# Pass outputs 4 to 6 evicted by ScalarE and added to x by DMA, in a new order of jobs

### What is the reference?

```python
x = x + 0.5 * ffn(layernorm(x))     # passes 0 to 3, one for each sequence
x = x + attn(layernorm(x))          # mixers 0 to 3: rmsnorm, conv, silu, three projections, a scan, out projection
x = x + 0.5 * ffn(layernorm(x))     # passes 4 to 7
# ffn, for one of the 4 sequences: the mean of its 1024 tokens picks 2 of 8 experts
# y = sum over the 2 experts e of weight[e] * (gelu(h @ w1[e] + b1[e]) @ w2[e] + b2[e])
```

### Which lines change?

In passes 4, 5 and 6 ScalarE copies the sum out of PSUM into yt (y_ps with the coefficient as its scale in pass 4, aux_ps in 5 and 6), and GpSimd issues a DMA that adds yt to x. What waited for update_x of these passes waits for the eviction, or, where it needs x itself or yt, for the DMA. The same forms for the mixers are there and unused. All job places in AT are new.

```diff
+ADDED_PASSES = (4, 5, 6)
+ADDED_MIXERS = ()
...
     "pe": {
...
-        "y_turn_y": {5: 2206, 6: 2426, 7: 2600},
+        "y_turn_y": {5: 2145, 6: 2362, 7: 4722},
     "dve": {
...
-        "y_update": {0: 384, 1: 722, 2: 1028, 3: 1352, 4: 1668, 5: 2315, 6: 2515, 7: 2584},
+        "y_update": {0: 19, 1: 601, 2: 1022, 3: 1519, 7: 4788},
     "act": {
-        "c_split_rest": {0: 19, 1: 60},
+        "c_split_rest": {0: 54, 1: 98},
...
-        "f_tanh": {1: 340, 2: 746, 3: 933, 4: 1333, 5: 1616, 6: 1946, 7: 2180},
+        "f_tanh": {1: 244, 2: 613, 3: 961, 4: 1147, 5: 1557, 6: 1918, 7: 2180},
...
-        "m_dt": {0: 660, 1: 1020, 2: 1346, 3: 1730},
-        "m_residual": {0: 700, 1: 946, 2: 1426, 3: 1624},
-        "m_swap": {0: 733, 1: 1060, 2: 1413, 3: 1750},
+        "m_dt": {0: 674, 1: 1028, 2: 1357, 3: 1704},
+        "m_residual": {0: 552, 1: 998, 2: 1267, 3: 1464},
+        "m_swap": {0: 709, 1: 1041, 2: 1373, 3: 1764},
...
-        "y_out": {5: 1992, 6: 2310, 7: 2540},
+        "y_out": {5: 1982, 6: 2311, 7: 2508},
+        "y_evict": {4: 1666, 5: 2130, 6: 2377},
     "pool": {
...
+        "y_add": {4: 2193, 5: 3098, 6: 5151},
     "sp": {
...
-        "y_store": {4: 2250, 5: 2335, 6: 2535},
+        "y_store": {4: 1909, 5: 3941, 6: 4226},
...
+            def add_y(q):
+                pool.wait_ge(y_evicted, 2 * added_passes(q + 1))
+                if in_tokens(q):
+                    pool.wait_ge(bias_added, 16 * token_passes(q + 1))
+                pool.dma_start(xt[:, q % B, :, :].rearrange("p t d -> p (t d)"), yt[:, :],
+                               accum_op=ALU.add).then_inc(y_added, 16)
...
             def pass_out(q):
...
+                if added_passes(q):
+                    act.wait_ge(y_added, 16 * added_passes(q))
...
+            def evict_y(q):
+                act.wait_ge(coef_ready, TOP * (q + 1))
+                if added_passes(q):
+                    act.wait_ge(y_added, 16 * added_passes(q))
+                for half in range(2):
+                    cols = slice(half * HALF, (half + 1) * HALF)
+                    if not in_tokens(q):
+                        act.wait_ge(y_turned, 2 * turned_passes(q) + 1 + half)
+                        nc.scalar.activation(yt[:, cols], aux_ps[:, cols], ACT.Copy).then_inc(y_evicted, 1)
+                        continue
+                    if half == 0:
+                        act.wait_ge(y_head_done, token_passes(q + 1))
+                    else:
+                        act.wait_ge(hid_used, SLOTS * (q + 1))
+                    nc.scalar.activation(yt[:, cols], y_ps[:, cols], ACT.Copy,
+                                         scale=coef[:, q % 2, 0:1]).then_inc(y_evicted, 1)
```

More of the change, by code:

```diff
@@ L50 @@
     "pe": {
[L51 to L58, removed]
@@ L59 @@
-        "y_turn_y": {5: 2206, 6: 2426, 7: 2600},
+        "f_norm": {1: 187, 2: 430, 3: 796, 4: 1146, 5: 1528, 6: 1852, 7: 2168},
+        "f_route": {1: 203, 2: 565, 3: 926, 4: 1167, 5: 1550, 6: 1891, 7: 2186},
+        "m_norm": {0: 488, 1: 826, 2: 1188, 3: 1483},
+        "m_dt": {0: 678, 1: 1035, 2: 1355, 3: 1721},
+        "m_v": {0: 719, 1: 1077, 2: 1396, 3: 1789},
+        "m_gate": {0: 917, 1: 1249, 2: 1576, 3: 1927},
+        "m_heads": {0: 941, 1: 1296, 2: 1666, 3: 2048},
+        "m_out": {0: 963, 1: 1315, 2: 1688, 3: 2075},
@@ L60 @@
+        "y_turn_y": {5: 2145, 6: 2362, 7: 4722},
     },
     "dve": {
[L62 to L76, removed]
[3 rows of a table removed]
-        "m_silu": {0: 611, 1: 998, 2: 1329, 3: 1658},
@@ L81 @@
[L81 to L94, removed]
-        "y_update": {0: 384, 1: 722, 2: 1028, 3: 1352, 4: 1668, 5: 2315, 6: 2515, 7: 2584},
+        "c_split_rest": {0: 1, 1: 5},
@@ new lines @@
+        "c_proj": {0: 3},
+        "c_pre_lo": {0: 7, 1: 10, 2: 12, 3: 14, 4: 15, 5: 128, 6: 132, 7: 249},
+        "c_mixer": {0: 17},
+        "f_stats": {1: 2, 2: 13, 3: 72, 4: 977, 5: 1541, 6: 1919, 7: 2493},
+        "f_normalise": {1: 6, 2: 16, 3: 371, 4: 1144, 5: 1640, 6: 1969, 7: 2506},
+        "f_scale_w2": {0: 4, 1: 305, 2: 757, 3: 1123, 4: 1479, 5: 1899, 6: 2423, 7: 3136},
+        "f_split_z": {1: 9, 2: 224, 3: 847, 4: 1338, 5: 1676, 6: 2085, 7: 2940},
+        "f_route": {1: 8, 2: 369, 3: 860, 4: 1304, 5: 1673, 6: 2027, 7: 2587},
@@ new lines @@
+        "f_split_w1": {1: 11},
+        "f_coef": {1: 18, 2: 583, 3: 1057, 4: 1467, 5: 1732, 6: 2270, 7: 2636},
+        "f_bias": {5: 2246, 6: 2483, 7: 3129},
+        "m_stats": {0: 20, 1: 626, 2: 1118, 3: 1531},
+        "m_normalise": {0: 135, 1: 725, 2: 1230, 3: 1553},
+        "m_clip": {0: 170, 1: 854, 2: 1413, 3: 1648},
[3 rows of a table added]
+        "m_silu": {0: 578, 1: 967, 2: 1493, 3: 1782},
+        "m_silu_lo": {0: 600, 1: 984, 2: 1504, 3: 1858},
+        "m_decay": {0: 628, 1: 1131, 2: 1585, 3: 1935},
@@ new lines @@
+        "m_dstep": {0: 744, 1: 1286, 2: 1660, 3: 2066},
+        "m_carry": {0: 684, 1: 1145, 2: 1611, 3: 1948},
+        "m_cos": {0: 648, 1: 1147, 2: 1602, 3: 1981},
+        "m_sin": {0: 724, 1: 1272, 2: 1643, 3: 1987},
+        "m_u": {0: 737, 1: 1318, 2: 1661, 3: 2026},
+        "m_u2": {0: 779, 1: 1376, 2: 1667, 3: 2281},
+        "m_scan": {0: 795, 1: 1410, 2: 1691, 3: 2356},
+        "m_scan2": {0: 858, 1: 1429, 2: 1742, 3: 2362},
+        "m_gated": {0: 939, 1: 1440, 2: 1843, 3: 2461},
@@ L96 @@
+        "m_add": {0: 974, 1: 1495, 2: 1873, 3: 2479},
+        "s_lo": {40: 1789, 41: 1909, 42: 1938, 44: 1990, 45: 2160, 46: 2355, 48: 2436, 49: 2474, 50: 2500, 51: 2505,
+            52: 2513, 53: 2648, 54: 2987, 55: 2996, 56: 3083, 57: 3171, 58: 3321, 59: 3379, 60: 4330},
+        "y_update": {0: 19, 1: 601, 2: 1022, 3: 1519, 7: 4788},
     },
     "act": {
-        "c_split_rest": {0: 19, 1: 60},
-        "c_pre_hi": {0: 170, 1: 180, 2: 190, 3: 300, 4: 413, 5: 448, 6: 456, 7: 464},
-        "c_proj_hi": {0: 290},
@@ L101 @@
-        "f_turn": {1: 220, 2: 426, 3: 820, 4: 1140, 5: 1506, 6: 1826, 7: 2150},
-        "f_split_w1": {1: 310},
-        "f_tanh": {1: 340, 2: 746, 3: 933, 4: 1333, 5: 1616, 6: 1946, 7: 2180},
[L104 to L108, removed]
-        "m_dt": {0: 660, 1: 1020, 2: 1346, 3: 1730},
@@ new lines @@
+        "c_pre_hi": {0: 163, 1: 164, 2: 171, 3: 275, 4: 283, 5: 315, 6: 390, 7: 409},
+        "c_proj_hi": {0: 265},
+        "f_turn": {1: 199, 2: 413, 3: 799, 4: 1142, 5: 1521, 6: 1851, 7: 2158},
+        "f_split_w1": {1: 222},
+        "f_tanh": {1: 244, 2: 613, 3: 961, 4: 1147, 5: 1557, 6: 1918, 7: 2180},
+        "f_split_w2": {5: 1673, 6: 1976, 7: 2307},
+        "m_scale": {0: 451, 1: 863, 2: 1183, 3: 1472},
+        "m_tap": {0: 508, 1: 886, 2: 1201, 3: 1504},
+        "m_silu": {0: 583, 1: 922, 2: 1287, 3: 1623},
@@ new lines @@
+        "m_silu_hi": {0: 617, 1: 986, 2: 1294, 3: 1670},
+        "m_dt": {0: 674, 1: 1028, 2: 1357, 3: 1704},
+        "m_residual": {0: 552, 1: 998, 2: 1267, 3: 1464},
+        "m_swap": {0: 709, 1: 1041, 2: 1373, 3: 1764},
+        "m_decay": {0: 826, 1: 1168, 2: 1546, 3: 1950},
+        "m_gate": {0: 912, 1: 1257, 2: 1625, 3: 1965},
+        "s_hi": {40: 1662, 41: 1696, 42: 1731, 44: 1804, 45: 1883, 46: 1888, 48: 1975, 49: 2005, 50: 2070, 51: 2106,
+            52: 2140, 53: 2190, 54: 2229, 55: 2271, 56: 2301, 57: 2365, 58: 2367, 59: 2417, 60: 2451},
@@ L117 @@
+        "y_out": {5: 1982, 6: 2311, 7: 2508},
+        "y_evict": {4: 1666, 5: 2130, 6: 2377},
+        "m_evict": {},
     },
     "pool": {
[L119 to L123, removed]
+        "f_rstd": {1: 1, 2: 199, 3: 535, 4: 1179, 5: 1835, 6: 2247, 7: 2920},
@@ L124 @@
+        "f_bias": {0: 2, 1: 227, 2: 921, 3: 1567, 4: 1971},
+        "m_rms": {0: 490, 1: 564, 2: 1272, 3: 1679},
+        "m_affine": {0: 527, 1: 855, 2: 1284, 3: 1691},
+        "m_carry": {0: 578, 1: 1286, 2: 2019, 3: 2828},
+        "y_add": {4: 2193, 5: 3098, 6: 5151},
+        "m_add": {},
     },
     "sp": {
-        "c_pre_out": {0: 342, 1: 349, 2: 374, 3: 385, 4: 497, 5: 503, 6: 509, 7: 565},
-        "f_load": {1: 310, 2: 601, 3: 966, 4: 1207, 5: 1572, 6: 1896, 7: 2206},
-        "y_store": {4: 2250, 5: 2335, 6: 2535},
+        "c_pre_out": {0: 2, 1: 3, 2: 4, 3: 5, 4: 151, 5: 190, 6: 561, 7: 714},
@@ L129 @@
+        "f_load": {1: 1, 2: 838, 3: 1092, 4: 1137, 5: 1711, 6: 2650, 7: 3537},
+        "y_store": {4: 1909, 5: 3941, 6: 4226},
     },
@@ L283, in macaron_kernel @@
         tail_up, x_final = sem("tail_up"), sem("x_final")
+        y_evicted, y_added, out_evicted, mix_added = sem("y_evicted"), sem("y_added"), sem("out_evicted"), sem("mix_added")
         y_head_done, bias_step, bias_added = sem("y_head_done"), sem("bias_step"), sem("bias_added")
@@ L321, in token_passes, with added_passes, updated_halves, added_mixers @@
             return sum(in_tokens(p) for p in range(q))
+        def added_passes(q):
+            return sum(p in ADDED_PASSES for p in range(q))
+        def updated_halves(q):
+            return 2 * sum(p not in ADDED_PASSES for p in range(q))
```

(74 more changed lines are left out.)

### What does the profiler show before the change?

The page is one execution under the profiler, slowest core; times in us unless marked ns, Lnnn a source line. Parts: engine busy times, 40 slices in busy tenths (PEclk is TensorE's granted clock), DMA queues, the critical chain, the costliest instruction groups (busy, mean ns, idle before and its releaser), DMA issues.

```text
span 257.3 us, 4589 instructions
## 1 busy us (share of the span) xinstructions
PE 250.5 (97%) x1530; PEld 217.0 (84%) x1530; DVE 211.1 (82%) x536; ACT 195.1 (76%) x236; POOL 82.8 (32%) x90
## 2 busy tenths in 40 slices
PE   7999999999999999999999999999999999999994
PEld 6889999998898879899879899888678687887894
DVE  4666578798589799999999999999999997675622
ACT  1364665866999877959848989999989957979550
POOL 5244207900029601886502947400306002000000
PEclk9999999999999999999999999999999999999999
DMA  6799559847000275521600700700006000670032
GB/s 161 239 281 325 83 151 316 208 168 255 12 3 1 28 127 195 60 25 36 234 0 0 85 0 0 248 0 0 0 8 243 0 0 3 181 210 17 0 84 83
DMA packets 21975, 26.18 MB, mean 102 GB/s; under 512 B 1280, under 2 KB 17152, under 8 KB 21952
## 3 DMA queue, kind: packets, MB, share of 16 engines
q1 hardware_dynamic: 15312, 22.39, 26.5%
q0 software_dynamic: 5280, 2.88, 9.3%
q10 hardware_dynamic: 1360, 0.62, 0.9%
HBM read 16.98 MB, written 6.29 MB: 90 GB/s over the span
## 4 chain that ended last, share of the span: by engine, by line
PE 92%; DMA 2%; ACT 2%; DVE 2%; issue 1%; SPq 0%; DVEq 0%; ACTq 0%
PE hid_ps L845 33%; PE y_ps L873 28%; PE y_ps L898 11%; PE aux_ps L984 6%; PE aux_ps L940 4%; PE aux_ps L1016 3%; PE aux_ps L1005 3%; PE y_ps L917 1%; PE aux_ps L965 1%; DMA xt<-x_dram 1%; ACT hid L639 1%; DMA m_tok<-wpack_dram 1%; ACT late L729 1%; PE y_ps L1028 1%; DVE f_stat L1097 1%
## 5 line engine op out<-in xcount | busy, mean ns | idle before, releaser
L845 PE MATMUL hid_ps<-z_hi,w_parts 128*128 128x512 f32 x256 | 84.0, 410 | 0.2 <-ACT w_parts L592 0.2
L873 PEld LDWEIGHTS y_ps<-w_sb,hid 128*128 128x128 f32 x640 | 77.1, 192 | 4.4 <-issue 1.3
L873 PE MATMUL y_ps<-w_sb,hid 128*128 128x128 f32 x640 | 78.2, 275 | 0.4 <-ACT hid L639 0.4
L639 ACT ACTIVATE hid<-hid_ps,w_sb 128x1024 f32<-128x1024 f32 x56 | 61.9, 1109 | 16.7 <-PE hid_ps L845 16.4
L845 PEld LDWEIGHTS hid_ps<-z_hi,w_parts 128*128 128x128 f32 x256 | 45.3, 189 | 9.3 <-issue 1.4
L845 PE MATMUL hid_ps<-z_lo,w_parts 128*128 128x512 f32 x128 | 40.1, 394 | 0.0
L1231 DVE TENSOR_TENSOR hid_lo<-hid,hid_hi 128x1024 fp32r<-128x1024 f32 x19 | 22.9, 1219 | 7.8 <-ACT hid_hi L646 7.8
L845 PEld LDWEIGHTS hid_ps<-z_lo,w_parts 128*128 128x128 f32 x128 | 24.1, 188 | 5.6
L646 ACT ACTIVATE hid_hi<-hid 128x1024 fp32r<-128x1024 f32 x19 | 19.6, 1055 | 1.3 <-PE y_ps L898 1.2
L486 POOL TENSOR_SCALAR bias_tok<-w_sb,coef 128x128 f32<-128x128 f32 x10 | 7.2, 728 | 39.3 <-DMA w_sb<-wpack_dram 25.4
L1118 DVE TENSOR_SCALAR f_tok<-xt,f_mv,f_rstd 128x128 f32<-128x128 f32 x64 | 17.7, 350 | 2.0 <-POOL f_rstd L464 1.9
(11 more groups left out here) (147 smaller groups left out, 460.5 us busy)
## 6 DMA issues: line engine op xcount, KB each, us to landing
w_parts<-w_split SPq DMA_DIRECT2D x12, 512.0 KB, 3.6
w_split<-mix_tmp SPq DMA_DIRECT2D x8, 512.0 KB, 4.8
w_sb<-wpack_dram SPq DMA_DIRECT2D x9, 322.5 KB, 3.9
xt<-bias_tok POOLq DMA_DIRECT2D x5, 512.0 KB, 6.8
late<-wpack_dram SPq DMA_DIRECT2D x2, 1024.0 KB, 7.1
w_sb<-wpack_dram SPq DMA_DIRECT2D x6, 258.5 KB, 4.5
xt<-x_dram SPq DMA_DIRECT2D x3, 512.0 KB, 8.5
out_dram<-xt SPq DMA_DIRECT2D x3, 512.0 KB, 3.2
```

Source lines behind the costliest of these rows:

```text
L639: nc.scalar.activation(hid[:, slot % HBUF, :], hid_ps[:, slot % 2, :], ACT.Gelu, bias=bias).then_inc(hid_ready, 1)
L845: last = nc.tensor.matmul(hid_ps[:, slot % 2, cols], w, z[:, q % 2, cols], start=first, stop=end)
L873: last = nc.tensor.matmul(y_ps[:, cols], hid[:, slot % HBUF, cols], w_sb[:, q % 2, k, W2_AT + f * P:W2_AT + (f + 1) * P], start=t == 0 and ...
```

### How long did it take before?

| | |
|---|---|
| time, median of 3 runs | 259.08 us (259.01 to 259.12) |
| span of the profiled execution | 257.3 us |
| TensorE busy | 250.5 us, 97% |
| VectorE busy | 211.1 us, 82% |
| ScalarE busy | 195.1 us, 76% |
| GpSimd busy | 82.8 us, 32% |
| chain that ended last | TensorE 92%, DMA 2%, ScalarE 2%, VectorE 2% |

### What was predicted before the run?

The prediction took TensorE to bound the kernel throughout. From 259.1 us it took 0.6 for an earlier Gelu at the head and 0.3 for stalls between 180 and 200 us: 258.2 us, 8 times in 10 between 257.0 and 260.7.

### What happened to the run time?

New time over old: 1.0034, so close to no change.

| | before | after |
|---|---|---|
| time, median of 5 runs | 259.08 us (259.00 to 259.45) | 260.14 us (259.47 to 260.43) |
| ratio, 95% interval | | 1.0034 (1.0021 to 1.0047) |
| span of the profiled execution | 257.3 us | 257.9 us |
| issue of the last store, in the span | 254.35 us | 255.29 us |
| TensorE / VectorE / ScalarE / GpSimd busy | 250.5 / 211.1 / 195.1 / 82.8 us | 251.0 / 208.5 / 199.0 / 81.2 us |

The kernel became slower by about 1.06 us. The spans differ by 0.6 us only, because they end 3.0 us after the last store's issue in one trace and 2.6 us after it in the other. The last store's issue is 0.94 us later, and this is the better measure of what the engines lost.

The account below looks back on a forecast made before the run.

Parts of the forecast that it names:

- TensorE bounds the kernel, and only its stalls count: Whole kernel: TensorE is busy from first slot to last, so taking three updates off VectorE saves nothing directly.
- The Gelu ahead of the split of the expert's tail: Kernel's head: first Gelu no longer queues behind the split; TensorE goes on at 14.2 and not 14.80, 0.6 us earlier.
- About half of the 0.56 us: Between 180 and 200 us: about half of the 0.56 us TensorE lost there goes, 0.3 us in the sum.
- The evictions balance on ScalarE: Passes 4 to 6: about 1.2 us more ScalarE work each, balanced by mixer 3's residual tiles moving earlier.
- The way to slower that the prediction named: Passes 4 and 5: ScalarE lacks slack, evictions of 1.2 us each reach TensorE, 260.9 us; chance of slower 0.25.
- The DMA is off the path: Accumulating DMA: only the store and yt's next use wait; a similar 512 KB one landed 6.8 us after issue.
- The sum, 259.1 - 0.6 - 0.3 = 258.2: Whole kernel: time before, less 0.6 us at the head and 0.3 between 180 and 200 us, gives 258.2 us.

### Why was the prediction wrong?

The main cause of the measured 1.06 us (259.08 to 260.14) is one place in the new order of VectorE's jobs. A second subtraction for hid_lo (a Gelu's output less its rounded part) stands ahead of the normalising of pass 7, and GpSimd's short f_ve (a constant added to the variances of the layer norm), on which the normalising depends, comes to an end only when VectorE's subtractions do: 2.27 us where it took 0.25. Between two points at which TensorE had done the same work in both kernels, 212 us and 223 us, the changed kernel's trace went from 0.20 us ahead to 1.00 us behind. With that one subtraction moved behind the normalising, and with evictions, DMAs and all other places as in the changed kernel, the kernel took 258.95 us, a ratio of 0.9997 (0.9988 to 1.0006) to the kernel before.

Point by point:

- TensorE bounds the kernel, and only its stalls count: right. VectorE lost 2.6 us of work and the time rose.
- The Gelu ahead of the split of the expert's tail wins 0.6 us at the head, kept to the end: right on what holds the Gelu up, mis-sized, and not kept. The first down-projection began 0.31 us earlier (14.80 to 14.49). The first up-projection ended later than the 12.8 estimated, and the Gelu could start only at 13.23. At 150 us, at equal work, TensorE was 0.27 us ahead, and losses behind that took more than this.
- About half of the 0.56 us that TensorE lost between 180 and 200 us goes: it went nearly whole (busy 19.44 to 19.97 us).
- The evictions balance on ScalarE thanks to the new order: so far as the runs tell, right, but the new order was needed. In the changed kernel TensorE, at equal work, won 0.79 us between 166 and 193 us, where pass 4 is evicted. In the old order the eviction of pass 4 alone took 259.78 us and those of passes 4, 5 and 6 took 260.74, against 258.99 and 259.09 before: 0.8 and 1.65 us more. The way to slower that the prediction named (evictions passing on to TensorE) is real in the old order and is not what happened in the changed kernel; that its 260.9 us lies close to the measured time is chance.
- The DMA is off the path, as only the store and the next use of yt wait for it: it held in the changed kernel, where the next copy into yt came late enough. In the old order with all three evictions that copy waited 1.82 us for it.
- The sum, 259.1 - 0.6 - 0.3 = 258.2: this step failed. It took the gains of the new order from two places, kept the head's to the end "because TensorE is full behind it", and so held all other places to be neutral. A full TensorE means only that nothing behind a place absorbs a loss. The sum had no term for new stalls in the other 200 us, though the diff set every place anew. There were two. At pass 7's normalising the turning of the eight tiles took 2.04 us and not 1.04, and moving one job gave back 1.2 us. Around pass 5's route matmul TensorE lost 0.86 us at equal work, 0.58 of it in one wait for ScalarE. That is ahead of the first eviction, so the order of jobs cost it and not the evictions, but which place does stays open. With pass 5's turned tiles put ahead of a Gelu on ScalarE, beside the move at pass 7, the kernel took 258.93 us, and with a projection on TensorE put behind the next down-projection as well 258.79, against 258.95 with the move at pass 7 alone: the wait went to the next place each time.

At equal work, from the start of the first up-projection to that of the last, the gains were 0.37 us at the head, 0.25 at a Gelu wait near 82 us that is gone and 0.79 between 166 and 193 us; the losses were 0.86 and 1.20 us and some 0.2 in small pieces that were not put down to a line. With the 0.07 us by which the first up-projection started later, that is the 0.94 us by which the last one did. No experiment put the evictions against VectorE's adding within the new order.

GpSimd's waiting fits what the Trainium skill says in "SBUF — State Buffer", section "Who interferes with whom": a VectorE instruction with two inputs in SBUF contends with a GpSimd instruction that reads SBUF, since its second input comes through a read interface that both share. The traces agree where the VectorE instruction started first: f_ve took 0.25 us with VectorE idle, 1.13 us beside one such subtraction and 2.27 us beside two, each time ending within 0.15 us of them, and at 148.68 us in the changed kernel 0.24 us beside a multiplication with one input in PSUM. Where GpSimd's power, which reads SBUF too, started first, neither was longer than usual (1.67 us, and 1.23 us for the subtraction).

### What carries over to other kernels?

When a change sets the order of many jobs anew, its named part is the smaller risk: look for every short job in a chain that a full engine waits for, and see what its engine shares with a neighbour in the new order. A wait inside a group of matmuls doesn't appear in a list of waits; compare the group's duration with that of its sisters. Moving work to an engine with some slack on average is free only where that engine has slack in that stretch, and a buffer that a DMA reads stays taken until it has landed.

### What did the runs show of the hardware?

- A GpSimd instruction on 128x8 elements (f_ve) stayed held through two VectorE subtractions run back to back (2.27 us, kernel after): it did not get in between them. In another run of the same two subtractions it got in after the first (1.13 us), and the power that follows (f_rstd), started beside the second, took 2.48 us and not 1.67.
- The other way round nothing was held: in the kernel before, a subtraction that started 0.15 us after GpSimd's power took 1.23 us, its usual time, and the power its usual 1.67.
- An accumulating DMA of 512 KB between buffers in SBUF landed after 4.6 us (median; once 8.0 in the old order with all three evictions) from rows of 4 KB, with 0.95 us of GpSimd for its issue. The bias, added from one row of 512 B repeated eight times, took 6.5 us, with 1.64 us for the issue.
